# Attention block on one core: two chunks projected from unsplit numbers, and f and g from unsplit numbers in two groups of tokens

## The chip, the core and the metric

The kernel runs on one core of a Trainium2 chip. Its time is the device time of one execution in microseconds. Before the change three runs took 3039.5, 3042.01 and 3042.42 us; the median is 3042.01. A core has TensorE (matrix products, results into PSUM), VectorE, ScalarE and GpSimd (elementwise work) and SyncE, which here issues DMA transfers. Each engine works through its own queue in order and waits on semaphores that others raise.

## The reference

The input `x` is 4 images of 56 x 56 tokens with 256 channels, in fp32. The reference does two residual blocks:

```python
# --- layer 0 (conv_preact) ---
x = x + _L0_conv_ref(_gn(x), L0_conv_w_qkv, L0_conv_w_proj)
# --- layer 1 (conv_preact) ---
x = x + _L1_conv_ref(_gn(x), L1_conv_Wf, L1_conv_bf, L1_conv_Wg, L1_conv_bg, L1_conv_Wh, L1_conv_bh)
```

`_gn` is a group norm over 32 groups of channels and the whole image. Layer 0 is softmax attention of all 3136 tokens of an image with 8 heads of 32, followed by a projection. Layer 1 is attention within each row of 56 tokens:

```python
f = jnp.einsum('bhwc,ck->bhwk', x, Wf) + bf
g = jnp.einsum('bhwc,ck->bhwk', x, Wg) + bg
h = jnp.einsum('bhwc,co->bhwo', x, Wh) + bh
scores = jnp.einsum('bhik,bhjk->bhij', f, g)
attn = jax.nn.sigmoid(scores)
out = jnp.einsum('bhij,bhjo->bhio', attn, h)
```

f and g have 32 channels each, h has 256.

## The kernel before, in words

There are three parts. `part_a` norms the input and makes q, k and v. `part_b` is layer 0's attention, 56 units of 448 queries, and fills the time from about 300 to 2742 us. `last_stage`, which alone is changed, is everything after: projection of layer 0, residual, group norm, layer 1. Its code is handed into `part_b`, because its first pieces run inside it.

The last stage goes by chunks: an image has 7 chunks of 448 tokens (8 rows of 56), so there are 28. Names start with `c_` in the profile; all PSUM banks of the stage are `c_bank`. For chunk n the work is:

- SyncE loads attention output `att` and the transposed input `xT` (`load_att`, `load_x`), five chunks ahead.
- ScalarE makes `att_high` (`split_att`, L957), a copy rounded to the narrower format fp32r, and GpSimd makes `att_low` = `att` - `att_high` (L1014). There are three such pairs of buffers.
- TensorE's `project(n)` (L853): for each of 2 halves of the output channels and 2 groups of input channels, `three_passes` (L264 to L266) multiplies high by high, high by low and low by high: 12 matmuls of 448 columns.
- VectorE adds the residual (`add_residual`, L1046) into `y` and takes the group norm's statistics (L1054).
- After the 7th chunk of an image, VectorE and TensorE average means and spread over the groups (L222, L241) and GpSimd takes the inverse root (L251).
- VectorE's `norm` (L1064) makes `yn`; ScalarE makes `yn_high` (L962) and VectorE `yn_low` (L1070).
- TensorE's `f_g(n)`: again `three_passes`, twice, with the 64 columns of Wf and Wg as the stationary operand and the 448 tokens moving: 6 matmuls, into 64 partitions of one bank. ScalarE's `evacuate_fg` (L968) copies f and g out with their biases, 32 partitions each.
- TensorE's `h_rows(n)`: 24 split matmuls for h. `scores` (L900), ScalarE's sigmoid (L974), `weighted_h` (L912), the residual `y` added by a transposing matmul (L868), ScalarE's `results` (L981) and SyncE's stores.

The order is written out by hand. Every engine runs `for s in range(N + BEHIND + 2)` with BEHIND = 9: in round s TensorE does f and g of chunk s - 9, the scores of s - 10, the weighted h of s - 11, (in some rounds) the group norm's means, the projection of chunk s, h of s - 9 and the residual of s - 10. ScalarE does in a round: f and g's copies, `yn_high` of s - 8, sigmoid, results, then the split of chunk s + 1. So rounds s = 9 to 27 have everything, the rounds up to 8 only projections, and the last eight with f and g none.

Where `part_b` ends, the stage's pieces stand inside its branch (the attention has a fast and an exact way, chosen by a loaded value): on TensorE `project(0)` behind the last weighted values and ahead of the last unit's row sums, on ScalarE three splits, on VectorE the residual of the first three chunks. Then each engine leaves the branch and goes on with `rest`.

The weights of f, g and h and their biases are loaded in round 2 (`load_rest`), since their place is free only then; ScalarE splits them in round 6 (L999), VectorE in round 7.

## Time and profile before

| | |
|---|---|
| time, median of 3 runs | 3042.01 us |
| the profiled execution's own time | 3038.89 us |
| its span, first to last instruction | 3037.1 us |
| mean granted TensorE clock | 0.993 |
| TensorE busy | 2965.4 us, 98% |
| VectorE busy | 2781.7 us, 92% |
| ScalarE busy | 2719.5 us, 90% |
| GpSimd busy | 435.4 us, 14% |

The busy shares are averages over the whole kernel, and nearly all of it is the attention. What the last stage does is seen only in views cut to its time. PE stands for TensorE's matmuls, PEld for its weight loads, DVE for VectorE, ACT for ScalarE, POOL for GpSimd, SP for SyncE. The profile counts an unsplit fp32 matmul as two records, a split one (fp32r) as one; where a row has x8, four unsplit matmuls may stand behind it. A matmul's length in a row has its way through the array in it, so the pace is read from start to start.

### The profile page before, as it was taken

How to read it: one execution, taken by the hardware profiler on the slowest of the kernel's cores; microseconds unless marked ns; L12 is line 12 of the kernel's file. 1: busy time of each engine (PE TensorE's matmuls, PEld its weight loads, DVE VectorE, ACT ScalarE, POOL GpSimd, SP SyncE). 2: the span in 40 equal slices, each digit the busy share in tenths (PEclk: the TensorE clock that was granted, in tenths of full speed). 3: DMA queues.
4: the chain of work that ended last, by engine and by line, in shares of the span. 5: the costliest groups of instructions: out<-in, count | busy, mean ns of one | idle time of the engine just before them, and what ended most of it. 6: DMA issues, size and time to landing. Idle time of an engine off the chain costs nothing.

```text
span 3037.1 us, 76819 instructions
## 1 busy us (share of the span) xinstructions
PE 2965.4 (98%) x32412; PEld 1388.3 (46%) x32412; DVE 2781.7 (92%) x2013; ACT 2719.5 (90%) x3445; POOL 435.4 (14%) x581
## 2 busy tenths in 40 slices
PE   7998999999999999999999999999999999997999
PEld 6887333333333333333333333333333333335887
DVE  5764999999999999999999999999999999997653
ACT  5655999999999999999999999999999999993444
POOL 2222011111111111111111111111111111113220
PEclk9999999999999999999999999999999999999999
DMA  8789332243224322432243224323432334224432
GB/s 306 301 312 358 93 57 50 53 122 59 51 51 123 60 48 53 124 60 47 54 123 59 47 53 125 55 49 54 126 54 50 54 61 114 52 48 152 152 94 72
DMA packets 144220, 301.76 MB, mean 99 GB/s; under 512 B 19576, under 2 KB 116304, under 8 KB 142864
## 3 DMA queue, kind: packets, MB, share of 16 engines
q1 hardware_dynamic: 119472, 207.72, 19.9%
q0 software_dynamic: 24416, 89.28, 18.2%
q8 instruction: 250, 4.10, 0.5%
q14 instruction: 82, 0.67, 0.1%
HBM read 117.43 MB, written 103.80 MB: 73 GB/s over the span
## 4 chain that ended last, share of the span: by engine, by line
ACT 51%; issue 25%; PE 14%; DVE 7%; POOL 1%; DMA 1%; ACTq 0%; DVEq 0%; SPq 0%; POOLq 0%
ACT b_prob L1512 50%; DVE b_other L1353 3%; PE c_bank L264 2%; PE c_bank L265 2%; PE c_bank L266 2%; DVE b_total L1353 2%; DVE b_total L1349 1%; PE a_bank L264 1%; PE b_scores L1323 1%; POOL a_xn_low L549 1%; PE a_bank L266 1%; PE a_bank L265 1%; PE c_bank L912 1%; PE c_bank L868 1%; PE b_scores L1294 1%
## 5 line engine op out<-in xcount | busy, mean ns | idle before, releaser
L1512 ACT ACTIVATE b_prob<-b_scores 128x448 f32<-128x448 f32 (+1 forms) x2800 | 2380.8, 918 | 11.7 <-DMA v_scratch<-a_v_st 7.5
L1304 PE MATMUL b_out<-b_prob,b_v_st 128*32 128x448 f32 x11200 | 1341.9, 551 | 0.8 <-ACT b_att L1359 0.6
L1294 PE MATMUL b_scores<-b_q_st,b_k_st 32*128 32x448 f32 x16800 | 1237.0, 395 | 9.1 <-issue 4.8
L1294 PEld LDWEIGHTS b_scores<-b_q_st,b_k_st 32*128 32x128 f32 x16800 | 695.7, 183 | 1049.9 <-ACT b_prob L1512 929.3
L1353 DVE TENSOR_TENSOR b_other<-b_other,b_prob 128x1792 f32<-128x1792 f32 x560 | 1130.9, 2019 | 6.2 <-DVE b_total L1353 0.5
L1353 DVE TENSOR_TENSOR b_total<-b_total,b_prob 128x1792 f32<-128x1792 f32 x560 | 1128.9, 2016 | 0.0
L1304 PEld LDWEIGHTS b_out<-b_prob,b_v_st 128*32 128x32 f32 x11200 | 227.5, 108 | 438.4 <-issue 428.3
L1647 POOL DMA_DIRECT2D b_total<-b_prob x55 | 46.7, 849 | 1197.1 <-ACT b_prob L1512 1115.7
L968 ACT ACTIVATE c_fg<-c_bank,c_bias_fg 32x448 f32<-32x448 f32 x56 | 35.1, 626 | 121.0 <-PE c_bank L266 120.3
L609 DVE SCALAR_TENSOR_TENSOR a_parts<-a_bank,a_parts 128x448 fp32r<-128x448 f32 x112 | 69.9, 624 | 62.7 <-ACT a_parts L505 62.7
L1671 POOL DMA_DIRECT2D b_inv<-inv_scratch x216 | 107.8, 504 | 116.9 <-DMA inv_scratch<-b_inv_few 113.5
L1349 DVE TENSOR_TENSOR b_total<-b_prob 128x1792 f32<-128x1792 f32 x56 | 113.1, 2020 | 12.0 <-ACT b_prob L1512 12.0
L1349 DVE TENSOR_TENSOR b_other<-b_prob 128x1792 f32<-128x1792 f32 x56 | 113.4, 2026 | 5.6 <-ACT b_prob L1512 4.5
L1666 POOL DMA_DIRECT2D inv_scratch<-b_inv_few x54 | 30.6, 566 | 469.3 <-DVE b_inv_few L1581 469.3
L264 PE MATMUL a_bank<-a_xn_high,a_w_high 128*128 128x448 f32 x224 | 86.3, 385 | 10.1 <-POOL a_xn_low L549 9.8
L1070 DVE TENSOR_TENSOR c_yn_low<-c_yn,c_yn_high 128x896 fp32r<-128x896 f32 x28 | 30.6, 1093 | 64.8 <-ACT c_yn_high L962 64.8
L505 ACT ACTIVATE a_parts<-a_bank 128x448 fp32r<-128x448 f32 x112 | 61.1, 545 | 28.7 <-PE a_bank L266 22.1
L1014 POOL TENSOR_TENSOR c_att_low<-c_att,c_att_high 128x896 fp32r<-128x896 f32 x28 | 63.2, 2264 | 152.9 <-ACT c_att_high L957 152.9
L266 PE MATMUL a_bank<-a_xn_high,a_w_low 128*128 128x448 f32 x224 | 82.6, 369 | 0.0
L265 PE MATMUL a_bank<-a_xn_low,a_w_high 128*128 128x448 f32 x224 | 82.5, 368 | 0.0
L1661 POOL DMA_DIRECT2D b_inv_few<-sums_scratch x54 | 31.4, 581 | 317.5 <-DMA sums_scratch<-b_sums 317.5
L517 ACT COPY a_v_st<-a_bank 128x256 f32<-128x256 f32 (+1 forms) x52 | 19.3, 372 | 57.7 <-PE a_bank L266 57.7
(145 smaller groups left out, 2049.7 us busy)
## 6 DMA issues: line engine op xcount, KB each, us to landing
b_total<-b_other POOLq DMA_DIRECT2D x55, 896.0 KB, 7.0
q_scratch<-a_parts SPq DMA_DIRECT2D x56, 448.0 KB, 7.5
k_scratch<-a_parts SPq DMA_DIRECT2D x56, 448.0 KB, 7.2
b_q_st<-q_scratch SPq DMA_DIRECT2D x56, 448.0 KB, 3.5
b_total<-b_prob POOLq DMA_DIRECT2D x55, 448.0 KB, 6.6
a_x_in<-in_x SPq DMA_DIRECT2D x28, 448.0 KB, 7.6
xT_scratch<-a_xT SPq DMA_DIRECT2D x4, 3136.0 KB, 10.3
att_scratch<-b_att SPq DMA_DIRECT2D x56, 224.0 KB, 1.9
```

Of the source, the lines that this page charges most:

```text
L264: nc.tensor.matmul(out, lh, rh, start=first, stop=False)
L265: nc.tensor.matmul(out, lh, rl, start=False, stop=False)
L266: return nc.tensor.matmul(out, ll, rh, start=False, stop=last)
L505: nc.scalar.activation(parts[:, n, 0, :], bank_q[i % 3][:, 0:CW], ACT.Copy, scale=SCALE) \
L609: v.scalar_tensor_tensor(out=parts[:, n, 1, :], in0=bank_q[i % 3][:, 0:CW], scalar=SCALE, in1=parts[:, n, 0, :].bitcast(F32), op0=ALU.mult ...
L1014: nc.gpsimd.tensor_tensor(att_low[n % SPLITS][:], att[:, n % AR], att_high[n % SPLITS][:].bitcast(F32), ALU.subtract).then_inc(att_split, 1)
L1294: last = nc.tensor.matmul(scores[:, bank_of(side, h), 0:CW], k_st[g][ks][rows, cols], q_st[rows, slot, qs, :], start=n == 0, stop=n == len ...
L1304: last = nc.tensor.matmul(out_ps[h * HD:(h + 1) * HD, 0:CW], v_st[g][:, kt, h * HD:(h + 1) * HD], prob[:, ring, h, :], start=kt == 0, stop ...
L1349: nc.vector.tensor_tensor(out, prob[:, ring(kt - 1)], prob[:, ring(kt)], ALU.add).then_inc(added, 1)
L1353: nc.vector.tensor_tensor(out, out, prob[:, ring(kt)], ALU.add).then_inc(added, 1)
L1512: nc.scalar.activation(prob[0:m, n % RING, to, :], scores[0:m, of, 0:CW], ACT.Exp, bias=-SHIFT) \
L1671: pool.dma_start(inv[h * HD:(h + 1) * HD, :], d["inv"][u, h:h + 1].broadcast_to([HD, CW])) \
```

## The change

`att` of the first two chunks (`WHOLE = 2`) is no longer split: `project` multiplies it as it is with `wp_all`, the unsplit projection weights, 4 matmuls of 448 columns instead of 12. The splits begin with chunk 2, in the buffers that chunk 0 had; the waits and counts follow (`load_att`, `split_att`, the first projection's wait). `f_g` multiplies the unsplit `yn` with the unsplit weights, and the 448 tokens go in two groups of 224: one into partitions 0 to 63 of the bank, the other into 64 to 127. So it is 4 matmuls of 224 columns, and `evacuate_fg` has four copies of 32 partitions x 224. h still comes from the split `yn`.

```diff
+    WHOLE = 2
...
-            sp.wait_ge(att_split, START + prior(n, AR))
+            if WHOLE <= n - AR:
+                sp.wait_ge(att_split, START + n - AR - WHOLE + 1)
+            elif n >= AR:
+                sp.wait_ge(p_done, START + 2 * (n - AR + 1))
...
+            for half in range(2):
+                for j, of in enumerate((bf, bg)):
+                    sp.dma_start(bias_fg[(2 * half + j) * CK:(2 * half + j + 1) * CK],
+                                 of.rearrange("(p a) -> p a", a=1)).then_inc(w_loaded, 16)
...
         def project(n):
-            pe.wait_ge(att_split, START + n + 1)
+            if n < WHOLE:
+                pe.wait_ge(att_loaded[n], START + 16)
+            else:
+                pe.wait_ge(att_split, START + n - WHOLE + 1)
...
+                    if n < WHOLE:
+                        last = nc.tensor.matmul(bank_p[ch][:, 0:CW], wp_all[:, g, ws], att[:, n, g, :],
+                                                start=g == 0, stop=g == G - 1)
...
         def f_g(n):
+            pe.wait_ge(normed, START + CH * (n + 1))
+            pe.wait_ge(fg_read, START + 4 * n)
+            for ch in range(CH):
+                for half in range(2):
+                    last = nc.tensor.matmul(bank_fg[half * 2 * CK:(half + 1) * 2 * CK, 0:HALF], w_all[:, ch, 0:FG],
+                                            yn[:, n % 2, ch, half * ROWS // 2:(half + 1) * ROWS // 2, :],
+                                            start=ch == 0, stop=ch == CH - 1)
+            last.then_inc(fg_done, 1)
+
+        def h_rows(n):
             pe.wait_ge(yn_split, START + n + 1)
...
         def first():
+            pe.wait_ge(wp_loaded, START + 16)
+            project(0)
+
+        def rest(banks_free):
             pe.wait_ge(wp_split, START + 2)
-            project(0)
...
-            for j in range(2):
-                nc.scalar.activation(fg[:, n % 2, j, 0:CW], bank_fg[j * CK:(j + 1) * CK, 0:CW], ACT.Identity,
-                                     bias=bias_fg[j * CK:(j + 1) * CK, :]).then_inc(fg_read, 1)
+            for half in range(2):
+                for j in range(2):
+                    rows = slice((2 * half + j) * CK, (2 * half + j + 1) * CK)
+                    nc.scalar.activation(fg[:, n % 2, j, half * HALF:(half + 1) * HALF], bank_fg[rows, 0:HALF],
+                                         ACT.Identity, bias=bias_fg[rows, :]).then_inc(fg_read, 1)
...
         def first():
-            split_att(0)
+            split_att(WHOLE)
...
             dve.wait_ge(yn_split, START + prior(n, 2))
+            dve.wait_ge(fg_done, START + prior(n, 2))
```

On TensorE's queue, where the attention ends (`b_out` is the last weighted values, `c_wp` the projection weights), there stands before:

```order
L1304 MATMUL b_out<-b_prob,b_v_st_4345 32x448 x3
L264 MATMUL c_bank<-c_att_high_4306,c_wp_high 128x448 [waits c_y_done,c_att_split,c_wp_split]
L265 MATMUL c_bank<-c_att_low_4307,c_wp_high 128x448
L266 MATMUL c_bank<-c_att_high_4306,c_wp_low 128x448
L264 MATMUL c_bank<-c_att_high_4306,c_wp_high 128x448
L265 MATMUL c_bank<-c_att_low_4307,c_wp_high 128x448
L266 MATMUL c_bank<-c_att_high_4306,c_wp_low 128x448
L264 MATMUL c_bank<-c_att_high_4306,c_wp_high 128x448 [waits c_y_done]
L265 MATMUL c_bank<-c_att_low_4307,c_wp_high 128x448
L266 MATMUL c_bank<-c_att_high_4306,c_wp_low 128x448
```

and in the changed kernel, where `b_scores<-b_total,ones` is the first of the row sums:

```order
L1329 MATMUL b_out<-b_prob,b_v_st_4345 32x448 x3
L871 MATMUL c_bank<-c_att,c_wp_all 128x448 [waits c_y_done,c_att_loaded0,c_wp_loaded]
L871 MATMUL c_bank<-c_att,c_wp_all 128x448
L871 MATMUL c_bank<-c_att,c_wp_all 128x448 [waits c_y_done]
L871 MATMUL c_bank<-c_att,c_wp_all 128x448
L1359 MATMUL b_scores<-b_total,ones 32x448 [waits b_exps,b_added]
L1359 MATMUL b_scores<-b_total,ones 32x448 x3
L1359 MATMUL b_scores<-b_other,ones 32x448 x4
```

Twelve instructions (two more of the triples follow the rows shown) have become four, and the wait for `c_att_split` and `c_wp_split` has become one for `c_att_loaded0` and `c_wp_loaded`. The row sums stand behind as they did.

In the last round with f and g, on TensorE again (`c_y` is the residual before them, `c_fg` the scores behind them), there stands before:

```order
L868 MATMUL c_bank<-ident,c_y 128x128 [waits c_z_done]
L868 MATMUL c_bank<-ident,c_y 128x128 x3
L264 MATMUL c_bank<-c_yn_high,c_w_high 64x448 [waits c_fg_read,c_yn_split]
L265 MATMUL c_bank<-c_yn_low,c_w_high 64x448
L266 MATMUL c_bank<-c_yn_high,c_w_low 64x448
L264 MATMUL c_bank<-c_yn_high,c_w_high 64x448
L265 MATMUL c_bank<-c_yn_low,c_w_high 64x448
L266 MATMUL c_bank<-c_yn_high,c_w_low 64x448
L900 MATMUL c_bank<-c_fg 64x56 [waits c_sig_done,c_fg_read]
L900 MATMUL c_bank<-c_fg 64x56 x7
```

and in the changed kernel (`L896` is f and g, `L920` the scores, `L932` the weighted h):

```order
L886 MATMUL c_bank<-ident,c_y 128x128 [waits c_z_done]
L886 MATMUL c_bank<-ident,c_y 128x128 x3
L896 MATMUL c_bank<-c_yn,c_w_all 64x224 [waits c_fg_read,c_normed]
L896 MATMUL c_bank<-c_yn,c_w_all 64x224 x3
L920 MATMUL c_bank<-c_fg 64x56 [waits c_sig_done,c_fg_read]
L920 MATMUL c_bank<-c_fg 64x56 x7
L932 MATMUL c_bank<-c_h_sb,c_weights 56x256 [waits c_h_read,c_sig_done]
L932 MATMUL c_bank<-c_h_sb,c_weights 56x256 x7
```

Six instructions of 448 columns have become four of 224, and the wait is for the normed chunk instead of its split. The copies that follow on ScalarE's queue go from two of 32x448 to four of 32x224.

## Rows read from the trace of the kernel before

**Rows 1.** The head of the page, and TensorE's busy time.

```profile
span 3037.1 us, 76819 instructions
...
PE 2965.4 (98%) x32412; PEld 1388.3 (46%) x32412; DVE 2781.7 (92%) x2013; ACT 2719.5 (90%) x3445; POOL 435.4 (14%) x581
```

**Rows 2.** Busy time of each engine in two stretches, count, granted clock, DMA.

```profile
2792.00:2967.00 175.00, 172.03 (x1534) 145.85 (x1532) 112.73 (x195) 80.96 (x129) 39.86 (x20) 1.00 0.40 122
2967.00:3037.00 70.00, 63.68 (x652) 52.46 (x652) 27.19 (x45) 31.08 (x55) 0.69 (x1) 0.97 0.24 73
```

**Rows 3.** Timeline of TensorE, one round: start, length, instruction, idle before it.

```profile
2887.92 0.44 PE L264 MATMUL c_bank<-c_yn_high,c_w_high 128*64 128x448 f32 x1
2888.21 0.36 PE L265 MATMUL c_bank<-c_yn_low,c_w_high 128*64 128x448 f32 x1
...
2889.00 0.36 PE L266 MATMUL c_bank<-c_yn_high,c_w_low 128*64 128x448 f32 x1
2889.30 0.68 PE L900 MATMUL c_bank<-c_fg 32*64 32x56 f32 x16
...
2897.14 0.44 PE L264 MATMUL c_bank<-c_yn_high,c_w_high 128*64 128x448 f32 x1
```

**Rows 4.** Timeline where attention ends: the load, TensorE, GpSimd and VectorE.

```profile
2517.62 0.38 SPq L797 DMA_DIRECT2D c_att<-att_scratch  x1
...
2741.44 0.96 PE L1304 MATMUL b_out<-b_prob,b_v_st 128*32 128x448 f32 x8 [0.18 <-ACT b_prob L1512]
...
2742.43 10.05 POOL L1014 TENSOR_TENSOR c_att_low<-c_att,c_att_high 128x896 fp32r<-128x896 f32 x3 [19.31 <-ACT c_att_high L957]
...
2744.41 2.02 DVE L1353 TENSOR_TENSOR b_other<-b_other,b_prob 128x1792 f32<-128x1792 f32 x1
...
2748.46 0.71 PE L264 MATMUL c_bank<-c_att_high,c_wp_high 128*128 128x448 f32 x1 [6.07 <-issue]
```

**Rows 5.** The busy view of the first projection alone (clock in the third last column).

```profile
2748.40:2753.10 4.70, 4.64 (x12) 3.80 (x12) 0.62 (x1) 0.00 (x0) 4.08 (x2) 0.51 0.35 98
```

**Rows 6.** Timeline of TensorE, the unsplit row sums of four heads.

```profile
2753.16 0.96 PE L1334 MATMUL b_scores<-b_total,ones 128*32 128x448 f32 x8
2753.94 0.94 PE L1334 MATMUL b_scores<-b_other,ones 128*32 128x448 f32 x8
```

**Rows 7.** Timeline from the second projection to the fifth, TensorE and VectorE.

```profile
2757.44 0.45 PE L264 MATMUL c_bank<-c_att_high,c_wp_high 128*128 128x448 f32 x1 [1.81 <-issue]
...
2766.91 1.16 DVE L1046 TENSOR_TENSOR c_y<-c_bank,c_xT 128x448 f32<-128x448 f32 x2 [2.53 <-issue]
...
2767.68 0.44 PE L264 MATMUL c_bank<-c_att_high,c_wp_high 128*128 128x448 f32 x1 [2.24 <-DVE c_y L1046]
```

**Rows 8.** Timeline of TensorE and GpSimd, chunks 7 and 9.

```profile
2778.73 0.45 PE L264 MATMUL c_bank<-c_att_high,c_wp_high 128*128 128x448 f32 x1
...
2787.70 2.17 POOL L1014 TENSOR_TENSOR c_att_low<-c_att,c_att_high 128x896 fp32r<-128x896 f32 x1 [2.87 <-ACT c_att_high L957]
...
2789.92 0.47 PE L264 MATMUL c_bank<-c_att_high,c_wp_high 128*128 128x448 f32 x1 [0.36 <-POOL c_att_low L1014]
```

**Rows 9.** Groups of instructions by line, of ScalarE: count, busy, mean ns, idle.

```profile
L968 ACT ACTIVATE c_fg<-c_bank,c_bias_fg 32x448 f32<-32x448 f32 x36 | 22.6, 626 | 86.4 <-PE c_bank L266 85.9
...
L974 ACT ACTIVATE c_weights<-c_bank 128x224 f32<-128x224 f32 x17 | 6.1, 359 | 0.4
```

**Rows 10.** Timeline of ScalarE, a copy of 448 columns without bias.

```profile
2742.52 0.53 ACT L1359 COPY b_att<-b_out 128x448 f32<-128x448 f32 x1 [0.17 <-PE b_out L1304]
```

**Rows 11.** Timeline of ScalarE and TensorE before a group norm's means.

```profile
2832.60 1.28 ACT L968 ACTIVATE c_fg<-c_bank,c_bias_fg 32x448 f32<-32x448 f32 x2 [3.74 <-PE c_bank L266]
...
2833.90 0.94 ACT L962 CAST c_yn_high<-c_yn 128x896 fp32r<-128x896 f32 x1
...
2835.27 0.38 PE L222 MATMUL c_bank<-c_moments,group_avg 128*128 128x2 f32 x2 [1.09 <-ACT c_weights L974]
```

**Rows 12.** Timeline of ScalarE at the weights' split.

```profile
2772.96 0.73 ACT L999 CAST c_w_high<-c_w_all 128x640 fp32r<-128x640 f32 x1 [6.49 <-DMA c_bias_h<-in_L_conv_bh]
```

More of the change, by code:

```diff
@@ L742, in last_stage @@
     w_low = late("w_low", [P, CH, FG + C], F32R)
-    bias_fg = late("bias_fg", [2 * CK, 1])
+    bias_fg = late("bias_fg", [4 * CK, 1])
     bias_h = late("bias_h", [P, 2, C])
@@ L850, in project @@
         def project(n):
-            pe.wait_ge(att_split, START + n + 1)
+            if n < WHOLE:
+                pe.wait_ge(att_loaded[n], START + 16)
+            else:
+                pe.wait_ge(att_split, START + n - WHOLE + 1)
+            part = (n - WHOLE) % SPLITS
             for ch in range(CH):
@@ L955, in split_att @@
             act.wait_ge(att_loaded[n % AR], START + 16 * (n // AR + 1))
[L956 to L957 removed]
+            act.wait_ge(p_done, START + 2 * freed_splits(n))
+            nc.scalar.copy(att_high[(n - WHOLE) % SPLITS][:], att[:, n % AR]).then_inc(att_split_high, 1)
         def split_yn(n):
```

42 lines of the change are left out of this document (19 added, 23 removed).

## The prediction

> **What bounds the kernel now.** I read the page's head first: 3037.1 us of span [rows 1], in an execution of 3038.89 us, which is 3.1 us below the median of the three timed runs (3042.01). The sum below is made against the profiled execution and moved to the median at the end. The change touches only the last stage, from about 2741 us on; so I read the busy times of that stage next. From 2792 to 2967 us TensorE is busy 172.03 us of 175, VectorE 112.73 and ScalarE 80.96; in the last 70 us TensorE has 63.68 and the others under half [rows 2]. So the steady part of this stage goes at TensorE's pace, and what a round saves on TensorE is time, as long as neither other engine's chain comes to be late.
>
> The timeline of TensorE in one round shows the term itself. f and g of a chunk start at 2887.92, the last of their six matmuls at 2889.00, the scores follow at 2889.30, and the next round's f and g start at 2897.14 [rows 3]: a round of 9.2 us, 1.38 of it f and g (1.08 for five gaps, of which the first, after another kind of matmul, is 0.28 and the rest 0.20 each, and 0.30 from the last start to the scores). Nothing in between waits for more than that.
>
> The third view is the timeline of all engines where attention ends. The last weighted values start at 2741.44 and end at 2742.4; the first projection starts at 2748.46. Between them stands GpSimd: its three subtractions take 10.05 us together, and since one of them costs 2.17 elsewhere [rows 4, 8], the first took about 5.8, while VectorE still added (its last add runs 2744.41 to 2746.43). TensorE idles some 6 us for that one operation, and then projects at a granted clock of 0.51, the lower of its two levels (1.2 GHz): 4.70 us for twelve matmuls [rows 5], which at full rate take 12 x 0.204, or 2.45.
>
> **Part 1: chunks 0 and 1 from unsplit numbers.** Chunk 0 then needs only its load and the weights. Its load was issued at 2517.62 [rows 4], over 200 us earlier, so nothing is left to wait for: TensorE goes on at 2742.4. What does an unsplit matmul of 448 columns cost? The trace has none with 128 output rows, but the row sums are unsplit: four of them (as eight records) fill 0.78 and 0.75 us, each record taking one step of 0.375 at 448 columns, four side by side in each step [rows 6]. One matmul is two steps, 0.75 us; four make 3.0 us, against 2.45 for twelve of the split kind. Lower bound of a chunk: the split price, 2.45; upper bound: the lower clock, 6.0. I take 3.0, since the clock was full up to 2742.
>
> So chunk 0 ends at 2745.4. The row sums of the last attention unit stand behind it in the queue and want VectorE's last add, 2746.43; they now start at 2746.5 instead of 2753.16: 6.66 us earlier. At the upper bound (6.0 us) they would start at 2748.4, and 1.9 of the gain would be gone. From the row sums to chunk 1 there are 4.28 us (2753.16 to 2757.44), 1.81 of them idle with nothing to wait for, at the jump out of the branch that holds the attention [rows 6, 7]; I leave that gap as it is, it hangs on the program's layout, which hardly changes. Chunk 1 costs 0.55 more than before (3.0 less 2.45), and the chain goes from it over VectorE's residual adds to its own jump (idle 2.53 before 2766.91) and to TensorE's fifth projection at 2767.68, which waits for that add [rows 7]. Its new start is 2767.68 - 6.66 + 0.5 = 2761.5: **6.2 us earlier**. The splits of chunks 2 to 4, done by ScalarE and GpSimd at the old times (by 2752.5), are ready well before 2753.7, when chunk 2 is due. On SyncE's queue the load of chunk 6 now waits for the projection of chunk 1 (2753.7 by this reckoning), and the loads behind it, then the weights and the biases, queue there. Chunk 6 itself is due only some 12 us later. Of the four small bias transfers two are new; I take 0.5 us of issue for each, and rival 3 has what that may cost.
>
> From there to the first round with f and g I shift everything by 6.2. The first f and g gain nothing more: the projection behind them starts at 2789.92, right as GpSimd ends its subtraction (2787.70 + 2.17) [rows 8], and that chain starts at the group norm, off TensorE.
>
> **Part 2: f and g of 28 chunks.** Six split matmuls become four unsplit ones of 224 columns, two groups of tokens in two halves of the array's output columns. By [rows 6] a step at half the columns is 0.375 / 2 = 0.19. Four steps if the halves run side by side: three gaps of 0.19, 0.08 more for the first, 0.30 at the end, 0.95 in all instead of 1.38. **0.43 us saved** in a round. One after the other it is eight steps, 7 x 0.19 + 0.08 + 0.30 = 1.71, a loss of 0.33. I take side by side: the four groups of [rows 6] do just that.
>
> ScalarE now copies f and g in four pieces. A piece of 448 columns takes 626 ns; the sigmoid of 224 columns takes 359, without a bias operand [rows 9]. The casting copy that follows two pieces starts 1.30 after the first (2832.60 to 2833.90), so they don't overlap [rows 11]. A copy of 448 columns without bias takes 0.53 [rows 10]; so 224 columns are worth 0.53 - 0.36 = 0.17 to 0.18 us, a piece of 224 with its bias takes about 447 ns, and four with their gaps 1.89: ScalarE has 0.59 more. Bounds: 4 x 0.36 = 1.44 and 4 x 0.65 = 2.60. It starts 0.43 earlier, so all behind it on ScalarE moves by +0.16 against the start of the round. In an ordinary round that is hidden: ScalarE is busy 80.96 of 175 us [rows 2], 4.3 of a round of 9.2, and would be 4.9 of 8.8. The last eight rounds have no projection (9.2 - 2.45 = 6.8, going to 6.3) and no split, ScalarE's load there is 0.9 smaller, and the cover is thinner but there. Were it gone, the round would lose up to the 0.59. But in the three rounds where a group norm's means are averaged, TensorE waits for the sigmoid (idle 1.09 before 2835.27 [rows 11]); there the 0.43 is swallowed and 0.16 is added: 3 x 0.16 = 0.5 us lost.
>
> The Trainium skill (ScalarE: Activation LUTs, What ACT_TABLE_LOAD costs) gives 280 ns + 0.833 ns a column with a bias pointer, which fits the 626 of this trace within 27 ns and says 467 for a piece, but it also lets back-to-back ones overlap by about 93 ns. The gap of 1.30 over two pieces shows no such overlap. By that rule of the skill four pieces are an estimated 1.50 us, and the three rounds would gain 0.23 each instead of losing 0.16: 1.2 us less in all.
>
> The new wait of VectorE's norm for the f and g of two chunks earlier costs nothing: it was met a round ago. Behind the relaxed wait (f and g no longer need VectorE's low part) the h rows take over the same wait, 4 us later in the round.
>
> **Sum.** Start -6.2. f and g: 28 chunks less the first (hidden) and the three at group norms, 24 x 0.43 = -10.3; the three +0.5. Together -16.0, so 3022.9 against 3038.9; against the median 3026.0. I name 3025.
>
> **Rivals.**
> 1. *The halves run one after the other.* This is the one on the slower side: 24 x 0.33 = +7.9, the three rounds of the means 3 x (0.16 + 0.76) = +2.8, the start -6.2: +4.5, 3046.5. For it: both halves load the same weights and read the same tile, and no row shows two groups of 64 with 128 input rows. Against it: [rows 6]. It decides once the halves share less than a third of their time. 5%.
> 2. *They share only in part*, midway between 0.75 and 1.50 of matmul time: f and g 1.33, saving 0.055; 24 x 0.055 = 1.3 gained, 3 x 0.54 = 1.6 lost, with the start -5.9: 3036.1. Against it stand the even steps of [rows 6]. The Trainium skill (TensorE: Matmul & The Clock Gate, Measured speedup vs the span model) has 2.38 for three column groups, not 3; in that proportion the four steps would be an estimated 0.95 instead of 0.75. The trace doesn't show such a loss. 6%.
> 3. *The start gives back.* ScalarE waits 6.49 us for the weights' last transfer, until 2772.96 [rows 12]; split, cast and subtraction (0.73 + 0.94 + 2.17) follow before chunk 7's projection at 2778.73 [rows 8]. The cluster of loads is denser now, and two transfers more stand ahead of this one: they end at 2776.8, 1.9 us ahead of it. If the transfer moves by 5 us less than the rest, chunk 7 is 3.1 us late. Half of the start's gain gone: 3029. 12%.
> 4. *A chain of ScalarE and VectorE takes over the rounds*, and f and g give nothing: only the start, -6.2, 3035.8. For it: VectorE's order of work holds waits for both others. Against it: it is busy 112.73 of 175 us, 5.9 of a round [rows 2], and 2.9 us of 8.8 stay free. 7%.
>
> The forecast itself has 70%. Its own range is 3020 to 3031: the clock fell in the stage's last 70 us too (mean 0.97, [rows 2]), and a change of timing may add such a stretch or spare one, 1.5 us each. For 8 in 10 I go from 3018 to 3035, which takes in rival 3 and most of rival 2's and 4's neighbourhood. 0.2% of this time, 6 us, is what a measurement can tell from no change. Faster by more than that: 0.91 (forecast, rival 3, half of 2 and 4, and some cases between); within it 0.04; slower 0.05.
>
> **What would show it.** In the trace after: the first projection starts within 0.3 us of the last weighted values, at clock 1.00, takes 3.0; the row sums follow VectorE's last add; the fifth projection starts near 2761.5. In a round: f and g records in pairs 0.19 apart, 0.95 to the scores, a period of 8.8, then 6.33. ScalarE's pieces near 450 ns. The wait before the means grows from 1.09 to about 1.7. Wrong it would be if the pairs stand 0.38 apart, if the projection behind the norm waits for GpSimd more often than once, or if the stage's clock shows more stretches at the lower level.

## The result and the profile after

Ten runs of the changed kernel have a median of 3033.67 us, ten of the kernel before beside them 3040.12: a ratio of 0.9976 with a 95% interval of 0.9968 to 0.9985. In a second series (below) it is 0.9979 (0.9967 to 0.9991). The change is worth some 6.5 us, between 4.6 and 9.7; 16 were forecast. It is faster by less than half of the forecast gain. The time lies in the wide range (3018 to 3035) and outside the forecast's own (3020 to 3031).

The head of the page after, answering to [rows 1]:

```profile
span 3030.5 us, 77019 instructions
...
PE 2961.0 (98%) x32460; PEld 1381.3 (46%) x32460; DVE 2779.8 (92%) x2013; ACT 2731.9 (90%) x3499; POOL 431.5 (14%) x579
```

The busy times of the last stage in the same windows, answering to [rows 2]:

```profile
2792.00:2967.00 175.00, 170.02 (x1598) 144.76 (x1597) 113.49 (x201) 93.59 (x172) 39.70 (x20) 1.00 0.41 125
2967.00:3030.50 63.50, 57.63 (x652) 46.76 (x650) 25.35 (x40) 33.80 (x68) 0.69 (x1) 0.99 0.26 80
```

TensorE is busy 170 of 175 us and still sets the pace; ScalarE has more to do (93.59 instead of 80.96) and stays far from it.

The timeline of TensorE and VectorE where attention ends, answering to [rows 4, 6, 7]:

```profile
2744.94 0.96 PE L1329 MATMUL b_out<-b_prob,b_v_st 128*32 128x448 f32 x8 [0.17 <-ACT b_prob L1537]
2745.83 3.27 PE L871 MATMUL c_bank<-c_att,c_wp_all 128*128 128x448 f32 x8
2749.99 0.96 PE L1359 MATMUL b_scores<-b_total,ones 128*32 128x448 f32 x8 [0.88 <-DVE b_other L1378]
...
2754.98 4.94 PE L871 MATMUL c_bank<-c_att,c_wp_all 128*128 128x448 f32 x8 [2.54 <-issue]
...
2767.15 1.16 DVE L1070 TENSOR_TENSOR c_y<-c_bank,c_xT 128x448 f32<-128x448 f32 x2 [2.94 <-issue]
...
2767.92 0.44 PE L264 MATMUL c_bank<-c_att_high,c_wp_high 128*128 128x448 f32 x1 [2.84 <-DVE c_y L1070]
```

The first projection follows the weighted values at once and has a step of 3.0 us a chunk (its record of 3.27 has the tail of the last matmul in it). The row sums wait for VectorE's last add and for nothing else. The second projection comes after 2.54 us of "issue" (1.81 before, [rows 7]) and lasts 4.94 instead of 3.27, at a granted clock of 0.62 (below).

TensorE and ScalarE around the group norm, answering to [rows 8, 12]:

```profile
2773.70 0.73 ACT L1022 CAST c_w_high<-c_w_all 128x640 fp32r<-128x640 f32 x1 [7.58 <-DMA c_bias_h<-in_L_conv_bh]
...
2778.76 0.35 PE L222 MATMUL c_bank<-c_moments,group_avg 128*128 128x2 f32 x2 [2.65 <-DVE c_moments L217]
2778.97 0.45 PE L264 MATMUL c_bank<-c_att_high,c_wp_high 128*128 128x448 f32 x1
...
2785.73 0.47 PE L264 MATMUL c_bank<-c_att_high,c_wp_high 128*128 128x448 f32 x1 [2.44 <-DVE c_spread L246]
...
2791.57 0.47 PE L264 MATMUL c_bank<-c_att_high,c_wp_high 128*128 128x448 f32 x1 [0.71 <-POOL c_att_low L1038]
```

The weights' last transfer now lands 0.74 us later on the clock than before, but chunk 7 (2778.97) follows the averaging of the means and doesn't wait for it.

A round of TensorE, answering to [rows 3]:

```profile
2877.35 1.04 PE L886 MATMUL c_bank<-ident,c_y 128*128 128x128 f32 x8
2878.31 0.98 PE L896 MATMUL c_bank<-c_yn,c_w_all 128*64 128x224 f32 x8
2879.22 0.67 PE L920 MATMUL c_bank<-c_fg 32*64 32x56 f32 x16
...
2886.26 1.03 PE L886 MATMUL c_bank<-ident,c_y 128*128 128x128 f32 x8
2887.23 0.98 PE L896 MATMUL c_bank<-c_yn,c_w_all 128*64 128x224 f32 x8
```

and of the kernel before the row that stands ahead of the first of [rows 3]:

```profile
2887.13 1.04 PE L868 MATMUL c_bank<-ident,c_y 128*128 128x128 f32 x8
```

f and g take 0.91 us to the scores (2878.31 to 2879.22) instead of 1.38: the two halves do run side by side. But from the residual's first transposing matmul to the first of f and g it is 0.96 (2877.35 to 2878.31) where it was 0.79 (2887.13 to 2887.92). The period is 8.92 here and 8.89 to 8.92 in every plain round, before 9.16 to 9.24.

ScalarE in a round and ahead of the first group norm's means, answering to [rows 9, 11]:

```profile
L991 ACT ACTIVATE c_fg<-c_bank,c_bias_fg 32x224 f32<-32x224 f32 x112 | 49.3, 440 | 99.2 <-PE c_bank L896 97.1
```

```profile
2835.99 0.38 PE L222 MATMUL c_bank<-c_moments,group_avg 128*128 128x2 f32 x2 [1.66 <-ACT c_weights L997]
...
2879.34 1.84 ACT L991 ACTIVATE c_fg<-c_bank,c_bias_fg 32x224 f32<-32x224 f32 x4 [3.92 <-PE c_bank L896]
2881.20 0.94 ACT L983 CAST c_yn_high<-c_yn 128x896 fp32r<-128x896 f32 x1
```

Read from the timelines, with all three profiles of each kernel (the first is the one shown; the others are from the experiments). V is the start of the last step of the last weighted values, 0.4 us behind the start that their row shows:

| us after V | before | changed |
|---|---|---|
| V itself | 2741.9, 2741.6, 2744.0 | 2745.4, 2744.2, 2742.6 |
| row sums | 11.30, 11.28, 11.15 | 4.62, 4.63, 4.63 |
| 2nd projection | 15.58, 14.97, 15.01 | 9.62, 9.28, 9.40 |
| 5th projection | 25.8, 25.2, 25.1 | 22.6, 22.2, 20.6 |
| first means | 36.7, 36.0, 36.0 | 33.4, 33.0, 33.0 |
| 10th projection | 48.07, 47.45, 47.44 | 46.21, 45.54, 45.51 |
| end | 295.2, 294.6, 293.1 | 285.1, 286.0, 285.9 |

From V to the end the means are 294.3 and 285.7: 8.6 us gained, 1.9 of it up to the 10th projection, 6.7 in the rounds behind it. V itself is 1.6 us later in the changed kernel by the means; it moves by over 2 us between profiles of one kernel.

### The profile page after: what moved, and what is told of

It is laid out like the page before. It is cut to its first block, busy times and chain, and to the rows that moved or that the text cites. A ratio compares the mean times of both kernels' runs of the same rounds, so it can differ in the third digit from the quotient of the medians.

```text
span 3030.5 us, 77019 instructions
## 1 busy us (share of the span) xinstructions
PE 2961.0 (98%) x32460; PEld 1381.3 (46%) x32460; DVE 2779.8 (92%) x2013; ACT 2731.9 (90%) x3499; POOL 431.5 (14%) x579
## 4 chain that ended last, share of the span: by engine, by line
ACT 50%; issue 26%; PE 14%; DVE 8%; DMA 1%; POOL 1%; ACTq 0%; SPq 0%; DVEq 0%; POOLq 0%
ACT b_prob L1537 50%; DVE b_other L1378 3%; DVE b_total L1378 2%; PE c_bank L264 2%; PE c_bank L266 2%; PE c_bank L265 2%; DVE b_total L1374 1%; PE a_bank L264 1%; PE b_scores L1348 1%; POOL a_xn_low L549 1%; PE a_bank L266 1%; PE a_bank L265 1%; PE c_bank L932 1%; PE c_bank L886 1%; PE c_bank L896 1%
## 5 line engine op out<-in xcount | busy, mean ns | idle before, releaser
L1537 ACT ACTIVATE b_prob<-b_scores 128x448 f32<-128x448 f32 (+1 forms) x2800 | 2380.8, 918 | 12.5 <-DMA v_scratch<-a_v_st 7.8
L991 ACT ACTIVATE c_fg<-c_bank,c_bias_fg 32x224 f32<-32x224 f32 x112 | 49.3, 440 | 99.2 <-PE c_bank L896 97.1
L505 ACT ACTIVATE a_parts<-a_bank 128x448 fp32r<-128x448 f32 x112 | 61.0, 545 | 29.5 <-PE a_bank L266 22.9
## 6 DMA issues: line engine op xcount, KB each, us to landing
xT_scratch<-a_xT SPq DMA_DIRECT2D x4, 3136.0 KB, 10.3
```

Of the source, the lines that this page charges most:

```text
L505: nc.scalar.activation(parts[:, n, 0, :], bank_q[i % 3][:, 0:CW], ACT.Copy, scale=SCALE) \
L1537: nc.scalar.activation(prob[0:m, n % RING, to, :], scores[0:m, of, 0:CW], ACT.Exp, bias=-SHIFT) \
```

## The experiments

Times are medians; the ratio is to the kernel before on the same chip.

| kernel | time, us | ratio, 95% interval | 10th projection after V | V to end |
|---|---|---|---|---|
| changed, again | 3033.68 | 0.9979 (0.9967 to 0.9991) | 45.5 | 286.0 |
| projections only | 3039.76 | 0.9992 (0.9983 to 1.0001) | 48.4 | 295.4 |
| f and g only | 3037.33 | 0.9988 (0.9979 to 0.9997) | 48.2 | 288.7 |
| f and g in one group | 3051.26 | 1.0031 (1.0021 to 1.0042) | 49.0 | 307.9 |
| 14 matmuls ahead of the jump | 3036.86 | 0.9992 (0.9983 to 1.0001) | 49.6 | 291.6 |
| and 20 at the norm | 3038.01 | 0.9991 (0.9982 to 1.0000) | 49.9 | 292.0 |
| VectorE leaves early | 3031.78 | 0.9977 (0.9966 to 0.9987) | 43.3 | 282.2 |
| 2nd projection in the branch | 3029.79 | 0.9966 (0.9954 to 0.9979) | 41.9 | 285.5 |
| both of these | 3028.16 | 0.9958 (0.9944 to 0.9971) | 41.6 | 282.3 |
| both, weights sooner | 3031.24 | 0.9968 (0.9956 to 0.9980) | 44.5 | 285.3 |
| the same, f and g behind h | 3029.58 | 0.9960 (0.9946 to 0.9973) | 43.2 | 283.4 |
| before, again | 3039.47 | 1.0001 (0.9992 to 1.0010) | 47.5 | 294.6 |

### The two parts apart

The changed kernel again, as the base of the series:

> The changed kernel once more, timed in five rounds and profiled again. Theory 1 (the last stage gained 10.05 us in the first profile, and the 3.5 us by which attention ended later there is chance): 3 to 10 us faster than before, and the last weighted values end near 2742 in some profiles and near 2745 in others, whatever the kernel. Rival (the change itself makes the part ahead longer, through the layout of the program): the end of attention stays near 2745.4 here and in every kernel with the change. Both expect the start (row sums to the second projection 5.0 us) and the rounds (8.92 us) as in the first profile if these are the kernel's own; if the branch's 4.7 us are chance, the gap goes back toward 4.3.

Only the two projections from unsplit numbers, with f and g as before:

```diff
-                for half in range(2):
-                    last = nc.tensor.matmul(bank_fg[half * 2 * CK:(half + 1) * 2 * CK, 0:HALF], w_all[:, ch, 0:FG],
...
+                last = three_passes(nc, bank_fg[0:2 * CK, 0:CW], (w_high[:, ch, 0:FG], w_low[:, ch, 0:FG]),
+                                    (yn_high[:, n % HR, ch, :, 0:SIDE], yn_low[:, n % HR, ch, :, 0:SIDE]),
+                                    ch == 0, ch == CH - 1)
```

> Only part 1: chunks 0 and 1 from unsplit numbers, f and g as before. My prediction had -6.2 us for it. Theory 1 (the gain of 6.7 us at the row sums is real, but two thirds of it are given back between there and chunk 9, at the jumps out of the branch, a stretch at the lower clock in the second projection, and the weights' load): -1 to -3 us, the row sums 4.6 us after the last weighted values start their last step and chunk 9's projection only 1 to 3 us earlier than before against the end of attention. Rival (the start's gain is whole and the clock's low stretches in one profile hid it): -5 to -6.5 us.

Only f and g, with both projections split as before:

```diff
-    WHOLE = 2
+    WHOLE = 0
...
-            pe.wait_ge(wp_loaded, START + 16)
+            pe.wait_ge(wp_split, START + 2)
```

> Only part 2: f and g unsplit in two groups, all chunks split as before. My prediction had -9.8 us. Theory 1 (a round saves 0.28, not 0.43, since the matmuls that load f and g's weights now start 0.20 after the last transposing matmul instead of 0.03): 24 rounds x 0.28 = -6.7, three rounds with means +0.45: -6.2 us. Rival (the rounds give 0.43 and the profile shows a chance): -9.8.

Measured: 0.1 us and 2.5 us of gain by the medians, 2.4 and 3.6 by the ratios; by the profiles, from V to the end, nothing (295.4 against 294.3) and 5.6.

The projections' first one ends as early as in the changed kernel (row sums at 4.63 there too), and all 6.7 us are gone by the 10th projection (48.4). But this profile is of the slowest of the eleven executions (3043.28 us), with 20.5 us at the low clock between V and that point, where the changed kernel has 10.2 to 13.7. So the runs leave from 5 us gained to nothing for this part: the theory's -1 to -3 lies inside, and the rival's -5 to -6.5 at the edge or out.

The f and g part has rounds of 8.91 by itself. By the profile it is near the theory's -6.2; the interval (0.9 to 6.4 us) reaches it only just, and excludes the rival's -9.8. From the first means to the 10th projection it takes 12.5 us here, as in the changed kernel, though the start is the old one.

### f and g in one group

```diff
-                for half in range(2):
-                    last = nc.tensor.matmul(bank_fg[half * 2 * CK:(half + 1) * 2 * CK, 0:HALF], w_all[:, ch, 0:FG],
-                                            yn[:, n % 2, ch, half * ROWS // 2:(half + 1) * ROWS // 2, :],
-                                            start=ch == 0, stop=ch == CH - 1)
+                last = nc.tensor.matmul(bank_fg[0:2 * CK, 0:CW], w_all[:, ch, 0:FG], yn[:, n % 2, ch],
+                                        start=ch == 0, stop=ch == CH - 1)
```

> f and g from unsplit numbers as in the changed kernel, but in one group: two matmuls of 448 columns into partitions 0 to 63, two evacuations as before; the start as changed. Separates the pairing from the unsplit type. Theory 1 (side by side is what saves the time; four records of 0.375 one after the other): 1.50 + 0.1 to 0.3 instead of 0.91 for f and g, a round 9.45 to 9.65 against 8.92, slower than the changed kernel by 0.6 x 24, or 14 us. On the 0.20 ahead of f and g: theory A (the second half of the output columns is what keeps the weights from being loaded under the transposing matmul) expects the gap back at 0.03; theory B (any unsplit matmul with fewer than 128 output columns waits there) expects 0.20 again.

Its timeline of TensorE in one round:

```profile
2835.93 1.04 PE L884 MATMUL c_bank<-ident,c_y 128*128 128x128 f32 x8
2836.89 1.72 PE L893 MATMUL c_bank<-c_yn,c_w_all 128*64 128x448 f32 x4
2838.54 0.67 PE L916 MATMUL c_bank<-c_fg 32*64 32x56 f32 x16
```

f and g take 1.65 us instead of 0.91: the pairing is worth 0.74 a round and makes the difference between 9 to 11 us lost (by the ratio and by the medians) and 6.5 gained. A round takes 9.65 us. The 0.96 ahead of f and g is the same with one group as with two, so it does not come from the pairing.

### What stands ahead of f and g

On a version with both jumps off the path (below), f and g of all chunks but the first of an image moved behind h:

```diff
-                if 0 <= n < N:
+                if 0 <= n < N and n % NC == 0:
                     f_g(n)
...
+                if 0 <= n + 1 < N and (n + 1) % NC:
+                    f_g(n + 1)
                 if 0 <= n - 1 < N:
                     residual(n - 1)
```

> The kernel with both jumps off the path and the weights asked for sooner, in which moreover the f and g matmuls of each chunk but the first of an image stand behind the split matmuls of h instead of behind the transposing matmuls of the residual. Theory A (the first unsplit matmul of f and g loses 0.14 us, two starts taking 0.44 us instead of 0.30, because its weights are not loaded beside a transposing matmul): behind the split matmuls the loss goes, a round takes 8.77 us instead of 8.91 and the stage is 3 us shorter. Theory B (it is lost behind whatever matmul stands there, as the first of unsplit matmuls): the loss moves with it and a round stays at 8.91 within 0.03. A new wait for the normalised chunk (which was ready 5.7 us before the f and g matmuls) is not expected, since they move by 1.7 us only.

Its timeline of TensorE, end of one round and of the next:

```profile
2873.81 0.98 PE L896 MATMUL c_bank<-c_yn,c_w_all 128*64 128x224 f32 x8
2874.72 1.09 PE L886 MATMUL c_bank<-ident,c_y 128*128 128x128 f32 x8
2875.74 0.67 PE L920 MATMUL c_bank<-c_fg 32*64 32x56 f32 x16
...
2882.87 0.98 PE L896 MATMUL c_bank<-c_yn,c_w_all 128*64 128x224 f32 x8
```

Theory A, with its round of 8.77, is out. Theory B has the loss right, which moved with f and g, and not the round: it is 9.06 where 8.91 was expected.

A record's start alone can mislead: split f and g start 0.03 behind the last transposing matmul and their second record follows 0.28 later instead of 0.20. So two starts are counted. Behind the transposing matmuls they take 0.31 for split f and g, no loss, and 0.44 for unsplit ones, where their steps would make 0.30: 0.14 lost. Behind split h it is 0.44 for 0.30 again. The transposing matmuls behind f and g take 0.45 for 0.29, and the scores lose another 0.14, behind f and g as behind the residual. So the loss lies at the changes into and out of unsplit f and g and at the scores: there are two such places in the changed kernel and three in this one, which is the 0.15 between 8.91 and 9.06. Why such a change costs time is not shown.

By the medians this run is 1.7 us faster than the one it is built on (3029.58 against 3031.24), with intervals that overlap: the loss is seen in the rounds and not in the whole time.

### The jump out of the branch and the clock

TensorE keeps working between the row sums and the jump, and in the second kernel also in the two waits at the norm:

```diff
+        def fill(m):
+            for _ in range(m):
+                nc.tensor.matmul(bank_fg[:, 0:P], k["ident"][:], k["ident"][:], start=True, stop=True)
...
                 row_sums(pe, u, u % 3, u % 2, 0, (NK * UNITS - 1) % RING)
+                fill(14)
```

> The changed kernel with 14 added matmuls of 128x128 into a free bank of PSUM behind the last row sums, ahead of the jump out of the branch; their result is read by nobody, so this run only keeps TensorE busy longer there. Theory (the start's 6.7 us are lost first at project(1), because TensorE stands idle in the jump and comes out of it at the low clock): the low-clock stretch at +10.5 us after the last weighted values goes, project(1) takes 3.0 us instead of 4.9, and project(3) ends 1.5 to 2 us sooner relative to that point (+15.1 to +15.5 instead of +17.0). Rival (the jump itself and VectorE's chain set project(3), the clock is only a companion): project(1) is faster but project(3) ends within 0.5 us of +17.0. On the whole time: 0 to -2 us against the changed kernel, since a later low-clock stretch before the group norm can take it back.

> As the run with 14 added matmuls ahead of the jump, and 10 such matmuls more in each of the two places where TensorE waits near the group norm (ahead of the averaging of the means, and ahead of the wait for the variances). Theory (the rest of the start's gain is lost to the low clock at project(7) and project(8), which follow these two idle times): both stretches of low clock go, from the means to project(9) it takes 10.5 to 11.4 us instead of 12.8, and the start of project(9) comes 3 to 4 us sooner than in the changed kernel (+42 to +43 instead of +46.2). Rival (the chain of VectorE and ScalarE through the group norm sets project(9), whatever TensorE's clock): M to project(9) stays within 0.7 us of 12.8, and the added matmuls may even delay the means.

The first of the two, TensorE's timeline:

```profile
2749.78 3.39 PE L939 MATMUL c_bank<-ident 128*128 128x128 f32 x28
2755.99 4.70 PE L871 MATMUL c_bank<-c_att,c_wp_all 128*128 128x448 f32 x8 [2.82 <-issue]
```

The theory missed. The added work was not laid into the jump's time: it took 3.1 us and the jump moved behind it, with an idle time of 2.82 instead of 2.54 and the low clock as before; the second projection came 3.6 us later, and the run is 3.2 us slower than the changed kernel by the medians instead of up to 2 faster. In a second profile of the same program (below) the idle time is 2.60 and the projection runs at the full clock, as it also does in one profile of the changed kernel. So nothing is shown of what the added matmuls do to the clock here.

Near the norm the clock differs between the two (one profile each), and the time does not. The busy views from the first means to the 10th projection, without and with the added matmuls there:

```profile
2781.00:2792.40 11.40, 8.04 (x37) 6.61 (x37) 7.87 (x19) 2.53 (x4) 2.89 (x2) 0.85 0.48 167
```

```profile
2780.50:2791.90 11.40, 9.01 (x57) 7.66 (x57) 7.88 (x19) 3.54 (x6) 2.88 (x2) 1.00 0.52 184
```

Both take 11.4 us, at a granted clock of 0.85 (one low stretch of 3.4 us, in the projection of chunk 8) and of 1.00. A low stretch at that place costs nothing. The second profile of the first program takes 12.7 us there, with one more low stretch, in the projection of chunk 7. So the theory's 10.5 to 11.4 was met, and not through its cause.

What was wrong in my reading of the second projection showed in a third profile of the changed kernel. There the second projection ran at the full clock. Its busy view, and then that of the first profile:

```profile
2751.90:2755.10 3.20, 3.10 (x9) 1.65 (x10) 0.62 (x1) 0.00 (x0) 1.31 (x1) 1.00 0.03 9
```

```profile
2754.90:2759.40 4.50, 4.42 (x8) 2.02 (x9) 0.62 (x1) 0.00 (x0) 1.07 (x1) 0.62 0.03 6
```

Against V it ended 1.9 us sooner than in the first profile and 1.4 sooner than in the second, and the 10th projection still started at 45.51, as in the second profile (45.54) with a low clock there: a low stretch came later (at the 5th chunk). The clock at this one place is not what holds the gain.

### Taking the jumps off the path

VectorE leaves the branch after one residual instead of three; TensorE takes the second projection into the branch (`c_second` is `project(1)`, which the rounds then leave out); both:

```diff
-    FIRST = 3
+    FIRST = 1
...
                 row_sums(pe, u, u % 3, u % 2, 0, (NK * UNITS - 1) % RING)
+                c_second()
```

> The changed kernel with VectorE leaving the branch after one chunk's residual instead of three, so that its jump lies beside the wait for project(1). Theory (the late start of VectorE's normal stream is a second holder of the gain): project(4) starts at about +19.6 us after the last weighted values instead of +22.5; project(1) stays as it is. Rival (TensorE's clock alone holds it): project(4) within 0.5 us of +22.5.

> The changed kernel with project(1) placed behind the row sums inside the branch, so that TensorE jumps after it, and not before. Theory (jump and low clock at project(1) cost the gain): project(1) starts at +6.9 us and takes 3.0 us at the full clock instead of starting at +9.6 with 4.9, and project(4) starts 3 to 4 us sooner (+18 to +19 instead of +22.5). Rival (VectorE's jump of 4.0 us and its three residuals hold the projections from project(3) on): project(1) as said, but project(4) no sooner than +21.

> The changed kernel with both engines' jumps taken away from the path: project(1) behind the row sums inside the branch, and VectorE leaving the branch after one residual. The rest of the weights is still asked for two chunks into SyncE's stream. Theory (with the jumps off the path the weights' last transfer sets project(7), as it did with VectorE's part alone, where it landed at +26.2 us after the last weighted values and project(7) waited 1.5 us for it): project(4) starts at +14 to +15 us, but project(7) no sooner than +29.5, and project(9) at about +42. Rival (the transfer starts sooner with the sooner residuals): project(7) at +26 and project(9) at +39. Time 3 to 6 us under the changed kernel.

With VectorE's part alone the 5th projection starts at 17.5, with TensorE's alone at 18.6, with both at 15.3 (19.6, 18 to 19 and 14 to 15 were expected). None of these has a low-clock stretch ahead of that point, and of the changed kernel's profiles only the third has none: 20.6 there (22.6 and 22.2 in the others). So like for like VectorE's jump is worth 3.1 us at this point, TensorE's 2.0, both 5.3. In the run with TensorE's part alone its own jump and VectorE's still show, in the timeline:

```profile
2752.06 3.27 PE L871 MATMUL c_bank<-c_att,c_wp_all 128*128 128x448 f32 x8
2755.63 0.44 PE L264 MATMUL c_bank<-c_att_high,c_wp_high 128*128 128x448 f32 x1 [0.29 <-issue]
...
2762.83 1.15 DVE L1073 TENSOR_TENSOR c_y<-c_bank,c_xT 128x448 f32<-128x448 f32 x2 [2.69 <-issue]
...
2763.60 0.44 PE L264 MATMUL c_bank<-c_att_high,c_wp_high 128*128 128x448 f32 x1 [2.82 <-DVE c_y L1073]
```

TensorE's jump stands behind the second projection now and leaves 0.29 us idle: four matmuls of 448 columns ahead of it cover nearly all of what the 14 of 128 columns, as long in time and at the same place, did not. Why the one kind covers it and the other does not is not shown.

With both, the next wait comes up. TensorE and ScalarE around the first means:

```profile
2768.90 0.72 ACT L1025 CAST c_w_high<-c_w_all 128x640 fp32r<-128x640 f32 x1 [7.87 <-DMA c_bias_h<-in_L_conv_bh]
...
2770.60 0.35 PE L222 MATMUL c_bank<-c_moments,group_avg 128*128 128x2 f32 x2 [2.65 <-DVE c_moments L217]
2772.67 0.74 PE L264 MATMUL c_bank<-c_att_high,c_wp_high 128*128 128x448 f32 x1 [1.71 <-POOL c_att_low L1041]
```

ScalarE waits for the weights, so its split of chunk 7 and GpSimd's subtraction come late, and TensorE waits 1.71 and starts chunk 7 at 28.2 after V (29.5 or later was expected). That is the mechanism of rival 3, and it decides once the jumps are gone. A low-clock stretch of 13.6 us follows, and of the 5.3 us some 4 are left at the 10th projection. It has the lowest median of the study, 0.9958 of the time before, 5.5 us below the changed kernel's. A second profile is less good: 284.7 from V to the end, outside the 282.3 within 1.5 that was expected, with 6.8 us more at the low clock, and its single execution beside one of the changed kernel took 3031.11 us against 3030.74. So the gain over the changed kernel is likely by the medians and not settled. Asking for the weights two chunks sooner does not help:

```diff
-                if s == 2:
+                if s == 0:
                     late_free(sp)
                     load_rest()
```

> The same with the rest of the weights asked for at SyncE's first turn, two chunks sooner. If the weights' transfer is what binds project(7) in the run beside it, it now starts 2.5 to 4 us sooner relative to the last weighted values and ends with it, project(9) at +38.5 to +40.5, 2 to 3 us under the run beside it. Rival (it does not bind, or the transfer only slows the first input chunks): the same within 1 us, or project(2) and (3) later.

The timeline of ScalarE and TensorE:

```profile
2765.06 0.94 ACT L981 CAST c_att_high<-c_att 128x896 fp32r<-128x896 f32 x1 [6.35 <-DMA c_att<-att_scratch]
...
2768.21 0.74 PE L264 MATMUL c_bank<-c_att_high,c_wp_high 128*128 128x448 f32 x1 [2.95 <-POOL c_att_low L1041]
```

The weights are split at 2765.90, 3 us sooner, but the inputs of the chunks wait behind them (ScalarE waits 6.35 us for one) and TensorE waits 2.95 for chunk 6; the 10th projection starts 2.9 later, where 1 to 3 sooner was expected.

### Where the attention ends

> The kernel before, profiled a second time. In the profiles of the changed kernel and its variants the last weighted values of the attention start at 2744.2 to 2746.1 us, and in the one profile of before at 2741.9, though no instruction ahead of them is changed. Theory (the stage ahead of the attention ends 2 to 3 us sooner or later from run to run, whatever the kernel): this profile shows the point anywhere from 2742 to 2746, and from there to the end 295.2 within 1.5 us. Rival (the changed kernels are later there by themselves, by 2 to 3 us, which would be a price of the change): 2741.9 within 0.5 us again.

> The kernel before, a third profile. If the place of the low-clock stretches in the first stage goes with the program, the first weighted values of the attention start at 305 to 306 us again (305.8 and 304.9 so far) and the first stage loses nothing at about 33 to 36 us. If it changes from execution to execution, the point may as well lie at 307 to 309.

> The changed kernel, a third profile. Goes with the program: first weighted values at 308 to 309 us (309.0 and 308.1 so far). Changes from execution to execution: 305 to 306 is as likely. From the last weighted values to the end 285 to 286 us in either case.

> The changed kernel with 14 added matmuls ahead of the jump, a second profile. Goes with the program: first weighted values at 305.5 us within 0.7 again, unlike the changed kernel beside it. Changes from execution to execution: anywhere from 305 to 309.

> The kernel with both jumps off the path, a second profile. Goes with the program: first weighted values at 308.0 us within 0.7 again. Changes from execution to execution: anywhere from 305 to 309. From the last weighted values to the end 282.3 us within 1.5.

Up to the second profile of before it looked as if the programs had their own place: V at 2741.9 and 2741.6 for before, at 2744 to 2746 for the changed kernel and its variants, ten profiles. The two runs with added matmuls, at 2742.0 and 2742.7, did not fit that even then. The last four executions (3038.93, 3030.74, 3036.41 and 3031.11 us, one each) undid the rest of it. The first weighted values of the attention start at 308.5 in before (304.9 and 305.8 earlier), 306.7 in the changed kernel (309.0, 308.1), 307.0 with added matmuls (305.5), 308.4 with both jumps off the path (308.0). It changes from execution to execution. The second profile with 14 added matmuls ahead of the jump has V at 2745.2, the 10th projection at 47.6 (first: 49.6) and 289.4 from V to the end (291.6). The busy views of the first stage tell how, first profile of before and then the third:

```profile
15.00:88.00 73.00, 59.64 (x357) 51.54 (x356) 49.12 (x98) 42.92 (x80) 16.84 (x8) 0.91 0.78 290
88.00:156.00 68.00, 63.98 (x410) 56.19 (x410) 46.10 (x92) 42.63 (x83) 15.57 (x8) 1.00 0.88 332
```

```profile
15.00:88.00 73.00, 59.92 (x354) 51.71 (x352) 48.38 (x96) 43.00 (x80) 16.82 (x8) 0.91 0.78 290
88.00:156.00 68.00, 65.08 (x406) 57.37 (x406) 44.97 (x90) 42.63 (x83) 15.55 (x8) 0.97 0.86 328
```

The third has a low-clock stretch of 3.4 us more, at 89 us, and VectorE's work behind it comes 1.6 us later. In the rounds one such stretch costs 1.5 us (a round of the means takes 12.48 with it in the third profile of the changed kernel and 10.99 without it in the first), in the projection of chunk 8 nothing. So one profile is not evidence for a difference of 3 us.

## Why the prediction was right or wrong

**Start, up to the row sums: right.** Load long there, 3.0 us a chunk at the full clock (3.30 us of window at 1.00 in the changed kernel), row sums 6.67 us earlier against V where 6.66 stood.

**Start, from the row sums to the first round: wrong, and the larger error.** The start was to give 6.2 us and gave 1.9. The steps that failed are "I leave that gap as it is", the second projection at 3.0 and "From there to the first round with f and g I shift everything by 6.2". By the means of the table the 6.6 us are 5.8 at the second projection, 3.6 at the fifth, 3.1 at the first means and 1.9 at the tenth. Half a us of the loss I had expected (the second projection's 3.0 against 2.45). Of the rest, by the means of the three profiles, some 1.3 us is jumps and 2.8 is clock.

- *TensorE's jump got longer*: 2.54, 2.19 and 2.31 us of idle time where before has 1.81, 1.22 and 1.40; some 0.9 us.
- *VectorE's jump* came next: its add waits 2.94 us of "issue" (2767.15) where it was 2.53 [rows 7], 2.4 to 2.5 in all three of before and 2.9 to 3.0 in the changed kernel, and the fifth projection waits for that add in both kernels; some 0.5 us. I had the row of VectorE's jump and moved it along with the rest. The experiments show that both jumps bind: like for like, 3.1 and 2.0 us come back at the fifth projection when one of them is off the path. They stood there before the change too, so these 5 us are no part of what the change lost.
- *The low clock* takes the rest, at other places in each profile. In the second projection it costs 1.7 us (first two profiles), in the fifth 1.6 (the third), and between the first means and the 10th projection 1.1 to 1.4 (all three): before takes 11.4 there every time, with one low stretch of 3.4 us in chunk 8's projection, the changed kernel 12.5 to 12.8, with 6.8 to 10.2 us in all. The difference arises between the projections of chunks 7 and 8, which stand 6.3 to 6.8 us apart instead of 5.3. Ahead of both lie idle times at the norm (2.65 and 2.44 us; 2.65 and 2.54 before), set by VectorE's and GpSimd's chain.

Why the low stretch begins at chunk 7 there stays open. It is not the earlier start, since f and g alone has it too (12.5 us), and it is not fixed to the program, since the one with 14 added matmuls has shown 11.4 and 12.7.

**Rival 3** had this loss in its result but not in its cause: chunk 7 did not wait for the weights in the changed kernel. It did once the jumps were gone.

**f and g: the halves side by side: right.** 0.91 against 0.95 forecast, and the steps are 0.18; in one group it is 1.65. The Trainium skill's 2.38 for three column groups (TensorE: Matmul & The Clock Gate, Measured speedup vs the span model), by which I estimated 0.95 for four steps, does not carry over to two: the trace has 0.18 a step of 224 columns, half of the 0.376 for 448 in one group.

**f and g, the size of a round's gain: wrong.** I took 0.43 and it is 0.30. The term was worked out from the first of f and g to the scores, and there it even gives 0.47; the 0.17 lost (0.14 counted over two starts) stands ahead of it, where I looked only at the row of [rows 3] that starts the block. 24 x 0.30 = 7.2 instead of 10.3. The nearest rows could have told: the scores, also unsplit, begin 0.30 behind f and g where the steps are 0.20.

The Trainium skill (TensorEngine Tiling (Array Packing), Tiling Modes) says that a change of tiling mode makes TensorE finish what it has in flight. The trace agrees only in part: split f and g have the same 128*64 shape behind the same 128*128 transposing matmuls and lose nothing over two starts ([rows 3] behind 2887.13), the unsplit ones lose 0.14 us, with two groups, and start as late with one. What differs in this case is unsplit against split.

**The three rounds of the means: right**, 10.96 and 10.99 instead of 10.81 and 10.84, in the third 8.55 instead of 8.37 (where no low stretch falls in it), and the wait 1.66 for about 1.7.

**ScalarE: right.** 440 ns a piece (447), 1.84 for four (1.89), and no round waits for it. The shorter price by the Trainium skill's overlap (ScalarE: Activation LUTs, What ACT_TABLE_LOAD costs; an estimated 1.50) is not what the trace shows.

The ledger: -7.2 + 0.45 in the rounds and -1.9 at the start give -8.65, and V to end shows -8.6. The medians' -6.4 has an interval down to -9.7 and holds that. Most of the 2 us between them lies ahead of V, 1.6 us later in the changed kernel by the means of three profiles; whether that is chance stays open.

## What to carry to other kernels

When work is pulled forward across the end of a branch, follow the gain past every engine's jump and up to the next chain that is set from elsewhere: 6.7 us arrived at the row sums and 1.9 at the first steady round, and two small moves (one more projection inside the branch, one engine out of it earlier) brought back 4 there. When matmuls change their kind, count from the last start of the kind before to the second start of the kind after, not within the block. Removing a wait shows that it binds, not that the change made it longer: compare its length before and after. And before a difference of some us between two profiles is explained, take a second profile of each.

## What the runs showed of the hardware

- A jump out of a branch cost TensorE 1.2 to 3.2 us of idle time. Fourteen matmuls of 128 columns ahead of it (3.1 us) moved it by as much; four of 448 columns (3.0 us) left 0.29 idle. VectorE's cost 2.4 to 3.1, and is hidden where VectorE would wait anyway.
- Unsplit f and g behind split or transposing matmuls lose 0.14 us over the first two starts (0.44 for 0.30), transposing ones behind unsplit f and g 0.16; split ones behind transposing ones nothing.
- Two groups of 64 output columns with 128 input rows run side by side with no loss: steps of 0.18 for 224 columns, against 0.376 for 448 in one group.
- Stretches of low clock (3.4 to 13.7 us long) lie at other places in each execution of the same program. One of 3.4 us costs 1.5 where TensorE sets the pace and nothing where another chain does (11.4 us at a granted clock of 0.85 and of 1.00).
